# A mixture-of-experts layer behind LoRA adapters on one core: the ranks' place on TensorE, and the order of loads, fills and stores on SyncE's queue

## Chip, cores and metric

One core of one Trainium2 chip. The time is that of the device for one execution of the program, in microseconds (us); a figure without more said is the median of several executions. Less is better.

## What is computed

2048 tokens (8 batches of 256) of width 512, float32. Each batch has one adapter out of 8. Then each token goes to its two best experts out of 8:

```
y      = x @ W.T + s[a_b] * (x @ A[a_b].T) @ Bm[a_b].T      # a_b: the adapter of the batch
logits = y @ w_gate                                         # 8 experts
top_logits, top_idx = top_k(logits, 2);  weights = softmax(top_logits)
h      = silu(y @ wi_0[e]) * (y @ wi_1[e])                  # for each chosen expert e, M = 256
out    = x + sum over the two experts of  weight * (h @ wo[e])
```

## The kernel before

Products keep float32 accuracy by splitting: a value is cut into a high part (ScalarE, a cast) and the rest (VectorE, `low`, whole minus high), and each product is three matmuls (high by high, high by low, low by high).

**First part, y.** `base(b, j)` makes one 128-token block of `x @ W.T` (twelve matmuls of 128x512, in one of three PSUM banks), `first_product(b)` makes `x @ A.T` and the logits' share together, `turn_b(b)` turns the adapter's B into place (two matmuls into the one bank `ps_b`, which `copy_b(b)` on ScalarE must have emptied before the next `turn_b`), `delta(b)` adds the adapter's part and finishes the two blocks of a batch. `copy_y(tb)` on ScalarE then empties block tb into `y_sb`, and `store_y(tb)` on SyncE's queue stores it in DRAM (`y_rows`). `logits(b)` and VectorE's `choose(b)` pick two experts per token. `W` and `w_gate` are multiplied out early (L932 to L946), so the logits do not wait for y.

**Routing.** When all batches are chosen (`chosen_done`), two small matmuls (L985, L986, "the ranks") count how many entries of each expert come before each token. VectorE makes of them each entry's slot, then one-hot tables (`onehots_done`, L744). 32 matmuls (`ps_list`, L994) turn these into the list of tokens of each of 39 tiles of 128 entries (`list_done`), and VectorE makes the indices (`idx_g`, L777). VectorE also splits the first three loaded weight pairs between the tables and the indices.

**Second part, 39 tiles.** GpSimd gathers the tile's y rows by an indirect DMA (`gather`, four slots) and adds the result into `out` by another (`scatter`). A tile takes on TensorE 12 up products, 6 down products, and 6 transposes. Gathers 0 to 3 wait until as many groups of four y blocks are stored as their tile needs (`y_groups`, raised by `group_stored` on SyncE's queue); gather 4 waits for all four groups. `out` holds a copy of x (`start_out`) before the first scatter. `y_rows` is first filled with x for blocks 4 to 15 (`fill`), and stores of blocks 4 and up wait for the two fills.

**Weights of the experts.** Each expert comes as three loads of 512 KB ("pairs", `load_expert`) and each pair is split by ScalarE and VectorE (`split_pair`). Pairs 0 to 8 (experts 0 to 2) are split before the tile loop, the others inside its first steps, by a table:

```
LATE_PAIRS = {-1: (9,), 0: (10, 11), 1: (12, 13), 2: (14, 15), 3: (16, 17), ...
```

So step 1 of ScalarE splits pairs 12 and 13, which are expert 4's. ScalarE, VectorE, TensorE and SyncE's queue each take their work strictly in the order in which it is written; every cross-engine dependence is a semaphore wait written by hand. The order of the program is therefore the schedule. On SyncE's queue (L369 to L427) loads, fills, stores of y and copies of x into `out` stand in one list.

Of the kernel before, what the change touches and what calls it, by code (L numbers as in the profile page):

```python
# [90 lines left out]
def build(nc, xT, x, wT, w, a_all, b_rows, b_all, experts, consts, late_consts, zeros, out):  # L91
# [139 lines left out]
    def const(c, n, rows=P):  # L231
        return sconst[0:rows, c:c + n]
# [97 lines left out]
    with block:  # L330

        @block.sync
        def _(sp):
            def load_x(b):
                sp.dma_start(x_raw[b][:], xT[b]).then_inc(x_in[b], 16)
# [11 lines left out]
            def load_expert(e):  # L347
                for i in range(PAIRS):
                    load_pair(e, i)

            def store_y(tb):
                sp.wait_ge(y_copied, tb + 1)
                sp.dma_start(y_rows[tb * P:(tb + 1) * P, :], y_sb[:, tb % Y_SLOTS]).then_inc(y_stored[tb % Y_SLOTS], 16)

            def start_out(part):
                rows = slice(part * 2 * P, (part + 1) * 2 * P)
                sp.dma_start(out[rows, :], x[rows, :]).then_inc(out_is_x, 16)

            def fill(first, last):

                rows = slice(first * P, last * P)
                sp.dma_start(y_rows[rows, :], x[rows, :]).then_inc(y_filled, 16)
# [13 lines left out]
            sp.dma_start(w_nat[:], w).then_inc(w_nat_in, 16)  # L376
            sp.dma_start(b_nat[:], b_all).then_inc(b_nat_in, 16)
            sp.dma_start(a_raw[:], a_all).then_inc(a_in, 16)
            sp.dma_start(b_raw[:], b_rows).then_inc(b_in, 16)
            load_x(1)  # L380
# [3 lines left out]
            load_expert(0)  # L384
            store_y(0)
            store_y(1)
            fill(GROUP, 10)
            store_y(2)
            store_y(3)
            fill(10, BLOCKS)  # L390
            load_expert(1)
# [3 lines left out]
            start_out(0)  # L395
# [5 lines left out]
            start_out(1)  # L401
            start_out(2)
            start_out(3)
            store_y(8)
            store_y(9)
            start_out(4)
            start_out(5)
# [3 lines left out]
            start_out(6)  # L411
            start_out(7)
# [4 lines left out]
            load_expert(4)  # L417
# [3 lines left out]
            group_stored(3)  # L421
            sp.wait_ge(y_done, BLOCKS)
# [7 lines left out]
        def _(act):  # L430
# [41 lines left out]
            split_wt(3)  # L472
            act.wait_ge(a_in, 16)
# [3 lines left out]
            split_x(1)  # L477
# [26 lines left out]
            scale_xa(5)  # L504
            copy_y(2)
            copy_y(3)
            scale_xa(6)
            copy_b(4)
            scale_xa(7)
            copy_b(5)  # L510
# [3 lines left out]
            copy_b(6)  # L514
            copy_b(7)
# [57 lines left out]
        def _(dve):  # L573
# [53 lines left out]
            dve.wait_ge(a_hi_done, 1)  # L627
            low(a_cat[:, :, :, 1, :], a_raw[:], a_cat[:, :, :, 0, :]).then_inc(a_lo_done, 1)
# [7 lines left out]
            dve.wait_ge(b_hi_done, 1)  # L636
            low(b_hl[:, 1], b_raw[:], b_hl[:, 0]).then_inc(b_lo_done, 1)
            split_x(1)
            shape = [P, BATCHES, 2 * RANK]
            V.tensor_scalar(select_r[:, :, 2 * THIRD:4 * THIRD], mask[:].unsqueeze(2).to_broadcast([P, BATCHES, 2 * THIRD]), 0.0, None, ALU.mult)  # L640
            for g in (0, 1, 4):
                final = V.tensor_tensor(select_r[:, :, g * THIRD:(g + 1) * THIRD], mask[:].unsqueeze(2).to_broadcast(shape),
                                        const(C_SAME, 2 * RANK).unsqueeze(1).to_broadcast(shape), ALU.mult)
            final.then_inc(b_select, 1)
# [7 lines left out]
            V.tensor_copy(tile2[:], const(C_TILE2, 2 * TILES))  # L652
            split_x(2)
# [204 lines left out]
        def _(pe):  # L858
# [106 lines left out]
            first_product(5)  # L965
            delta(1)
            turn_b(4)
            logits(4)
            first_product(6)
            base(2, 0)  # L970
            logits(5)
            first_product(7)
            turn_b(5)
            logits(6)
            logits(7)
            base(2, 1)
            turn_b(6)
            delta(2)
            turn_b(7)
            base(3, 0)  # L980
# [5 lines left out]
            mm(ps_count, ones[:], all_chosen, start=True, stop=True).then_inc(rank_done, 1)  # L986
            base(3, 1)
# [121 lines left out]
```

## Time and profile before

| | |
|---|---|
| median of 3 runs | 286.69 us (286.51 to 287.22) |
| the profiled execution | 287.04 us |
| its span (first to last instruction) | 285.2 us |
| TensorE busy | 265.5 us (93%) |
| VectorE, ScalarE, GpSimd busy | 132.4, 128.7, 113.7 us |
| chain that ended last, by engine | PE 69%, DVE 12%, DMA 10%, ACT 2%, rest queues and issue |
| DMA traffic | 52.98 MB, mean 186 GB/s |

The profile calls TensorE PE, VectorE DVE, ScalarE ACT, GpSimd POOL and SyncE SP; SPq and POOLq are the queues that issue DMAs. All times inside the trace count from the start of the span. A row of a timeline gives start, length, engine, line, operation and, in brackets, how long the engine sat idle before it and what ended that wait. The program is one long stretch on TensorE: up to about 84 us the first part and the routing, from there the 39 tiles.

### The profile page before, as it was taken

The page shows a single profiled execution, that of the slowest core. Times are in us where ns is not written, and L with a number is a line of the kernel's source. Part 1 is how long each engine was busy: PE and PEld are TensorE (multiplying, and loading weights), DVE is VectorE, ACT ScalarE, POOL GpSimd, SP SyncE. Part 2 cuts the span into 40 slices and gives each one's busy share as a digit, 9 for nine tenths or more (in the row PEclk, how much of TensorE's full clock was granted, in tenths as well). Part 3 has the DMA queues.
Part 4 walks back from the last instruction along what each step waited for, and adds up shares of the span by engine and source line. Part 5 has one row for each costly group of instructions (what it writes and reads, how often), then busy time and mean ns, then how long its engine had stood idle before and what let it go on. Part 6 is the DMA issues. An engine that isn't in the chain of part 4 may idle for free.

```text
span 285.2 us, 4976 instructions
## 1 busy us (share of the span) xinstructions
PE 265.5 (93%) x1342; PEld 214.7 (75%) x1342; DVE 132.4 (46%) x297; ACT 128.7 (45%) x244; POOL 113.7 (40%) x93
## 2 busy tenths in 40 slices
PE   8989997997987987999999999999999999999980
PEld 3549896777866866888888888888888888888870
DVE  3295853699938776455232323232323232323210
ACT  5366855570527756545343434343434343434330
POOL 0033120000350675463556364556464646452333
PEclk9999999999999999999999999999999999999998
DMA  7995878985699799656485657475566565565255
GB/s 235 407 410 223 288 269 325 399 279 223 221 321 410 241 347 353 139 81 127 90 136 95 128 95 127 90 127 98 97 126 126 96 123 99 93 128 74 37 76 74
DMA packets 17574, 52.98 MB, mean 186 GB/s; under 512 B 2384, under 2 KB 2400, under 8 KB 17200
## 3 DMA queue, kind: packets, MB, share of 16 engines
q0 software_dynamic: 8848, 21.06, 39.7%
q1 hardware_dynamic: 8704, 31.62, 29.9%
q8 instruction: 14, 0.23, 0.3%
q14 instruction: 8, 0.07, 0.1%
HBM read 38.26 MB, written 22.28 MB: 212 GB/s over the span
## 4 chain that ended last, share of the span: by engine, by line
PE 69%; DVE 12%; DMA 10%; ACT 2%; issue 2%; SPq 2%; POOLq 1%; POOL 0%; ACTq 0%
PE bank L1012 17%; PE bank L1067 11%; PE bank L1069 11%; PE bank L1068 11%; PE bank L1051 5%; PE bank L880 4%; DMA out<-scaled,idx_s 3%; DVE weights L588 3%; DMA x_raw<-in_xT 3%; DMA yg<-y_rows,idx_g 3%; PE bank L1058 3%; PE bank L867 2%; PE bank L868 1%; DVE q_val L743 1%; PE bank L915 1%
## 5 line engine op out<-in xcount | busy, mean ns | idle before, releaser
L846 POOL DMA_INDIRECT out<-scaled,idx_s x39 | 62.6, 1606 | 76.8 <-ACT scaled L541 36.6
L833 POOL DMA_INDIRECT yg<-y_rows,idx_g x39 | 43.2, 1108 | 60.7 <-issue 48.9
L1067 PE MATMUL bank<-weights,yt_hi 128*128 x156 | 64.6, 414 | 0.0
L1069 PE MATMUL bank<-weights,yt_hi 128*128 x156 | 61.1, 391 | 0.0
L1068 PE MATMUL bank<-weights,yt_lo 128*128 x156 | 60.8, 389 | 0.0
L1012 PE MATMUL bank<-weights,it_hi 128*128 x160 | 55.1, 387 | 1.0 <-ACT scaled L541 0.8
L588 DVE TENSOR_TENSOR yt_lo<-bank,yt_hi 128x512 fp32r<-128x512 f32 x39 | 27.0, 691 | 56.7 <-ACT yt_hi L560 56.7
L560 ACT CAST yt_hi<-bank 128x512 fp32r<-128x512 f32 x39 | 22.9, 587 | 50.4 <-PE bank L1051 50.3
L555 ACT ACTIVATE inter<-bank 128x256 f32<-128x256 f32 x39 | 15.1, 386 | 51.5 <-PE bank L1069 51.5
L784 DVE TENSOR_TENSOR inter<-inter,bank 128x256 f32<-128x256 f32 x39 | 16.4, 420 | 47.0 <-ACT inter L555 47.0
L1012 PEld LDWEIGHTS bank<-weights,it_hi 128*128 128x128 f32 x160 | 29.8, 188 | 7.6 <-issue 1.7
L1069 PEld LDWEIGHTS bank<-weights,yt_hi 128*128 128x128 f32 x156 | 29.3, 188 | 6.7
L1068 PEld LDWEIGHTS bank<-weights,yt_lo 128*128 128x128 f32 x156 | 29.5, 189 | 4.9
L1067 PEld LDWEIGHTS bank<-weights,yt_hi 128*128 128x128 f32 x156 | 29.4, 188 | 4.7
L1012 PE MATMUL bank<-weights,it_lo 128*128 x80 | 30.7, 384 | 0.0
L588 DVE TENSOR_TENSOR weights<-raw,weights 128x1024 fp32r<-128x1024 f32 x24 | 28.3, 1219 | 4.4 <-ACT weights L455 4.4
L541 ACT ACTIVATE scaled<-bank,w_tile 128x512 f32<-128x512 f32 x38 | 26.4, 695 | 2.6 <-DMA out<-scaled,idx_s 1.6
L880 PE MATMUL bank<-wt_hi,x_hi 128*128 128x512 f32 x64 | 25.4, 410 | 1.6 <-DVE x_lo L588 1.2
L1051 PE MATMUL bank<-lconst,yg 128*128 128x128 f32 x156 | 23.6, 273 | 2.6 <-DMA yg<-y_rows,idx_g 2.6
L1051 PEld LDWEIGHTS bank<-lconst,yg 128*128 128x128 f32 x156 | 19.3, 141 | 8.4 <-DMA yg<-y_rows,idx_g 2.6
L880 PE MATMUL bank<-wt_hi,x_lo 128*128 128x512 f32 x64 | 25.0, 391 | 0.0
L880 PE MATMUL bank<-wt_lo,x_hi 128*128 128x512 f32 x64 | 25.0, 391 | 0.0
(152 smaller groups left out, 300.9 us busy)
## 6 DMA issues: line engine op xcount, KB each, us to landing
raw<-in_experts SPq DMA_DIRECT2D x24, 512.0 KB, 10.6
y_rows<-y_sb SPq DMA_DIRECT2D x16, 256.0 KB, 5.4
out<-in_x SPq DMA_DIRECT2D x8, 512.0 KB, 5.6
x_raw<-in_xT SPq DMA_DIRECT2D x7, 512.0 KB, 10.9
y_rows<-in_x SPq DMA_DIRECT2D x2, 1536.0 KB, 8.9
wt_raw<-in_wT SPq DMA_DIRECT2D x4, 256.0 KB, 4.0
w_nat<-in_w SPq DMA_DIRECT2D x1, 1024.0 KB, 7.9
yg<-y_rows,idx_g POOLq DMA_INDIRECT x39, 4.3
```

Of the source, the lines that this page charges most:

```text
L541: nc.scalar.activation(scaled[:, par], ps_o[par][:], ACT.Copy, scale=w_tile[:, i]).then_inc(t_scaled, 1)
L560: nc.scalar.copy(yt_hi[:, (par + 1) % 2], ps_yt[(par + 1) % 2][:].rearrange("p (k n) -> p k n", k=KD)).then_inc(t_yt_hi, 1)
L588: return V.tensor_tensor(out, whole, high.bitcast(F32), ALU.subtract)
L784: V.tensor_tensor(inter[:], inter[:], ps_h[(par + 1) % 2][:, M:2 * M], ALU.mult).then_inc(t_inter, 1)
L833: pool.indirect_dma_start(yg[:, s], None, y_rows, bass.IndirectOffsetOnAxis(idx_g[:, t:t + 1], 0)).then_inc(yg_in[s], 16)
L846: pool.indirect_dma_start(out, bass.IndirectOffsetOnAxis(idx_s[:, t:t + 1], 0), scaled[:, s], None, compute_op=ALU.add).then_inc(added[s], 16)
L880: mm(ps_y[tb % Y_RING][:], (x_lo if n == 2 else x_hi)[b][:, k, cols], (wt_lo if n == 1 else wt_hi)[:, k], start=(k == 0 and n == 0), stop= ...
L1012: return mm(out[:, cols], left, right[:, cols], start=(n == 0), stop=(n == 3 * KM - 1))
L1051: final = nc.tensor.transpose(ps_yt[(t + 1) % 2][:, k * P:(k + 1) * P], yg[:, s, k * P:(k + 1) * P], ident)
L1067: mm(ps_h[par][:], yt_hi[:, par, k], hi(e_up, k), start=(k == 0), stop=False)
L1068: mm(ps_h[par][:], yt_lo[:, par, k], hi(e_up, k), start=False, stop=False)
L1069: final = mm(ps_h[par][:], yt_hi[:, par, k], lo(e_up, k), start=False, stop=(k == KD - 1))
```

## The change

Only the order in which each engine's work is written changes; no operation is added or removed. Six moves:

- **x1 first.** The load of batch 1's x goes ahead of the three loads for A and B, and so do its splits on ScalarE and VectorE; VectorE's small setup work now stands ahead of all three.
- **B's products.** `turn_b(4)` to `turn_b(7)` move up, each by one place or two, and `base(2, 1)` is cut in two halves around `turn_b(7)`. On ScalarE `copy_b(4)` to `copy_b(7)` move ahead of the `copy_y` beside them.
- **Ranks.** The two rank matmuls go right behind `base(2, 1)`, ahead of `delta(2)`, `base(3, 0)`.
- **Fills.** Both fills go right behind expert 0's loads, ahead of every y store.
- **Copies of x into out.** All eight move up the queue, by two to seven y stores.
- **Expert 4.** Its three loads go from between the y stores 13 and 14 to behind `group_stored(3)`, that is behind the landing of all y stores.

SyncE's queue:

```diff
             sp.dma_start(w_nat[:], w).then_inc(w_nat_in, 16)
+            load_x(1)
             sp.dma_start(b_nat[:], b_all).then_inc(b_nat_in, 16)
             sp.dma_start(a_raw[:], a_all).then_inc(a_in, 16)
             sp.dma_start(b_raw[:], b_rows).then_inc(b_in, 16)
-            load_x(1)
             load_x(2)
...
             load_expert(0)
+            fill(GROUP, 10)
+            fill(10, BLOCKS)
             store_y(0)
             store_y(1)
-            fill(GROUP, 10)
+            load_expert(1)
+            start_out(0)
+            start_out(1)
             store_y(2)
             store_y(3)
-            fill(10, BLOCKS)
-            load_expert(1)
+            start_out(2)
+            start_out(3)
+            start_out(4)
             sp.wait_ge(y_filled, 32)
             store_y(4)
             store_y(5)
-            start_out(0)
...
             store_y(6)
             store_y(7)
-            start_out(1)
-            start_out(2)
-            start_out(3)
+            start_out(5)
+            start_out(6)
             store_y(8)
             store_y(9)
-            start_out(4)
-            start_out(5)
+            start_out(7)
             group_stored(1)
             store_y(10)
             store_y(11)
-            start_out(6)
-            start_out(7)
             sp.wait_ge(list_done, 1)
             load_expert(3)
             store_y(12)
             store_y(13)
-            load_expert(4)
             group_stored(2)
             store_y(14)
             store_y(15)
             group_stored(3)
+            load_expert(4)
             sp.wait_ge(y_done, BLOCKS)
```

ScalarE and TensorE:

```diff
             split_wt(3)
+            split_x(1)
             act.wait_ge(a_in, 16)
...
-            split_x(1)
             act.wait_ge(g8_done, 1)
...
             scale_xa(5)
+            copy_b(4)
             copy_y(2)
             copy_y(3)
             scale_xa(6)
-            copy_b(4)
+            copy_b(5)
             scale_xa(7)
-            copy_b(5)
+            copy_b(6)
+            copy_b(7)
             split_pair(0)
             copy_y(4)
             copy_y(5)
-            copy_b(6)
-            copy_b(7)
...
             first_product(5)
+            turn_b(4)
             delta(1)
-            turn_b(4)
             logits(4)
             first_product(6)
+            turn_b(5)
             base(2, 0)
             logits(5)
             first_product(7)
-            turn_b(5)
+            turn_b(6)
             logits(6)
             logits(7)
-            base(2, 1)
-            turn_b(6)
-            delta(2)
+            base(2, 1, (0, 1))
             turn_b(7)
-            base(3, 0)
+            base(2, 1, (2, 3))
             pe.wait_ge(setup_done, 1)
             pe.wait_ge(b_copied, BATCHES)
             pe.wait_ge(chosen_done, 1)
             all_chosen = chosen[:].rearrange("p t e -> p (t e)")
             mm(ps_rank, upper[:], all_chosen, start=True, stop=True)
             mm(ps_count, ones[:], all_chosen, start=True, stop=True).then_inc(rank_done, 1)
+            delta(2)
+            base(3, 0)
             base(3, 1)
```

On VectorE (not shown) the split of A, the split of B and `split_x(1)` trade places with the setup operations of L630 to L652.

On TensorE behind `base(2, 1)`, whose last two matmuls stand at the top (x_hi_64 and x_lo_65 are batch 2's x, x_hi_67 is batch 3's; L901 and L902 are `turn_b`, L908 `delta`, L984 and L985 the ranks in the new numbering); what stood before has a minus, what stands now a plus:

```order
 L880 MATMUL bank<-wt_lo,x_hi_64 128x512
 L880 MATMUL bank<-wt_hi,x_lo_65 128x512
-L901 MATMUL bank<-b_hl,select_r 96x512 [waits b_copied,b_select,b_lo_done]
-L902 MATMUL bank<-b_hl,select_r 96x512
+L984 MATMUL bank<-chosen,upper 128x128 [waits chosen_done,b_copied,setup_done]
+L985 MATMUL bank<-chosen,ones 128x128
 L908 MATMUL bank<-b_st,xa_st 128x512 [waits b_copied,xa_lo_done]
 L908 MATMUL bank<-b_st,xa_st 128x512
-L901 MATMUL bank<-b_hl,select_r 96x512 [waits b_copied,b_select,b_lo_done]
-L902 MATMUL bank<-b_hl,select_r 96x512
 L880 MATMUL bank<-wt_hi,x_hi_67 128x512 [waits y_copied,x_lo_done]
```

The two `turn_b` around `delta(2)` have gone up the order, and the ranks stand ahead of `delta(2)` and of the twelve matmuls of `base(3, 0)`, behind which they stood.

On SyncE's queue from the last y stores to expert 5's loads (raw_53, raw_54, raw_55 are experts 3, 4, 5):

```order
-L357 DMA out<-in_x 16x8192 x2
 L345 DMA raw_53<-in_experts 128x1024 [waits list_done]
 L345 DMA raw_53<-in_experts 128x1024 x2
 L353 DMA y_rows<-y_sb 128x512 [waits y_copied] x2
-L345 DMA raw_54<-in_experts 128x1024 x3
 L353 DMA y_rows<-y_sb 128x512 [waits y_stored3,y_stored2,y_stored0,y_stored1,y_copied]
 L353 DMA y_rows<-y_sb 128x512 [waits y_copied]
-L345 DMA raw_55<-in_experts 128x1024 [waits y_stored3,y_stored2,y_stored0,y_stored1,xa_done,y_done]
+L345 DMA raw_54<-in_experts 128x1024 [waits y_stored3,y_stored2,y_stored0,y_stored1]
+L345 DMA raw_54<-in_experts 128x1024 x2
+L345 DMA raw_55<-in_experts 128x1024 [waits xa_done,y_done]
```

Ahead of the last two y stores only expert 3's loads are left, and expert 4's first load now waits for all y stores to land.

On SyncE's queue at the start (x_raw_63 is batch 1's x):

```order
 L376 DMA w_nat<-in_w 128x2048
-L377 DMA b_nat<-in_b_all 128x512
-L378 DMA a_raw<-in_a_all 128x512
-L379 DMA b_raw<-in_b_rows 128x512
 L335 DMA x_raw_63<-in_xT 128x1024
+L378 DMA b_nat<-in_b_all 128x512
+L379 DMA a_raw<-in_a_all 128x512
+L380 DMA b_raw<-in_b_rows 128x512
```

Batch 1's x is now ahead of three loads of 256 KB.

## Rows read from the trace of the kernel before

**Rows 1.** Stretches: us, busy PE, PEld, DVE, ACT, POOL; PEclk, DMA share, GB/s

```profile
20.00:24.00 4.00, 3.70 (x35) 2.98 (x34) 4.00 (x10) 2.41 (x5) 0.41 (x1) 1.00 1.03 410
24.00:28.00 4.00, 4.00 (x35) 3.87 (x34) 1.61 (x9) 2.94 (x8) 1.79 (x4) 1.00 0.32 128
...
120.00:140.00 20.00, 20.00 (x102) 16.70 (x101) 10.02 (x17) 10.31 (x20) 10.32 (x8) 1.00 0.58 102
```

**Rows 2.** Timeline of PE, 16 to 114 us: start, length, what, idle before

```profile
17.68 0.50 PE L880 MATMUL bank<-wt_hi,x_hi 128*128 128x512 f32 x1 [1.20 <-DVE x_lo L588]
...
21.62 0.67 PE L946 MATMUL bank<-g_all,select 128*32 128x8 f32 x16 [0.30 <-DVE g_all L655]
...
48.08 0.44 PE L901 MATMUL bank<-b_hl,select_r 128*96 128x512 f32 x1 [1.51 <-ACT b_st L465]
...
51.31 0.23 PE L985 MATMUL bank<-chosen,upper 128*128 128x128 bf16 x1
...
65.61 3.04 PE L994 MATMUL bank<-q_val,r_eq 128*128 128x195 bf16 x32 [2.01 <-DVE r_eq L727]
...
84.45 0.63 PE L1051 MATMUL bank<-lconst,yg 128*128 128x128 f32 x4 [0.66 <-DMA yg<-y_rows,idx_g]
86.13 0.66 PE L1051 MATMUL bank<-lconst,yg 128*128 128x128 f32 x4 [1.05 <-DMA yg<-y_rows,idx_g]
...
101.33 0.66 PE L1051 MATMUL bank<-lconst,yg 128*128 128x128 f32 x4 [0.86 <-DMA yg<-y_rows,idx_g]
...
113.65 0.44 PE L1058 MATMUL bank<-lconst,inter 128*128 128x128 f32 x2 [1.02 <-DVE inter L784]
```

**Rows 3.** The chain that ended last: start, length, what

```profile
6.37 8.83 DMA x_raw<-in_xT
15.22 1.05 ACT x_hi L442
16.30 1.32 DVE x_lo L588
...
75.63 8.69 DMA yg<-y_rows,idx_g
...
99.01 9.89 DMA out<-scaled,idx_s
```

**Rows 4.** Timeline of DVE: the choice of the experts done

```profile
45.01 0.29 DVE L691 TENSOR_TENSOR chosen<-onehot 128x128 bf16<-128x128 f32 x1
```

**Rows 5.** Timeline of ACT: last two y copies, step 1's splits, step 4's scaling

```profile
83.60 1.07 ACT L461 COPY y_sb<-bank 128x512 f32<-128x512 f32 x2 [4.88 <-PE bank L908]
...
91.91 2.00 ACT L455 CAST weights<-raw 128x1024 fp32r<-128x1024 f32 x2
...
108.97 0.69 ACT L541 ACTIVATE scaled<-bank,w_tile 128x512 f32<-128x512 f32 x1 [1.59 <-DMA out<-scaled,idx_s]
```

**Rows 6.** Timeline of POOL: gather 4

```profile
94.53 1.64 POOL L833 DMA_INDIRECT yg<-y_rows,idx_g x1 [11.49 <-SPq L367]
```

**Rows 7.** DMAs issued at 72.3, 79.95, 84.65, 93.88, 94.5 us: KB, us to landing

```profile
y_rows<-y_sb SPq DMA_DIRECT2D x1, 256.0 KB, 2.0
...
raw<-in_experts SPq DMA_DIRECT2D x1, 512.0 KB, 11.2
...
y_rows<-y_sb SPq DMA_DIRECT2D x1, 256.0 KB, 9.0
...
raw<-in_experts SPq DMA_DIRECT2D x1, 512.0 KB, 3.9
...
raw<-in_experts SPq DMA_DIRECT2D x1, 512.0 KB, 4.8
```

**Rows 8.** DMA issues of the whole span: KB each, median us to landing

```profile
y_rows<-y_sb SPq DMA_DIRECT2D x16, 256.0 KB, 5.4
...
y_rows<-in_x SPq DMA_DIRECT2D x2, 1536.0 KB, 8.9
...
out<-scaled,idx_s POOLq DMA_INDIRECT x39, 4.9
```

More of the change, by code:

```diff
@@ L626, in _ @@
             split_wt(3)
-            dve.wait_ge(a_hi_done, 1)
-            low(a_cat[:, :, :, 1, :], a_raw[:], a_cat[:, :, :, 0, :]).then_inc(a_lo_done, 1)
             dve.wait_ge(const_in, 16)
@@ L635, in _ @@
             chain(V.tensor_copy(gate[:], const(C_GATE, EXPERTS, ROWS).unsqueeze(1).to_broadcast([ROWS, BATCHES, EXPERTS])))
[L636 to L644, printed above, removed]
             shape = [AROWS, BATCHES, ADAPTERS]
@@ L652, in _ @@
             V.tensor_copy(tile2[:], const(C_TILE2, 2 * TILES))
+            shape = [P, BATCHES, 2 * RANK]
+            V.tensor_scalar(select_r[:, :, 2 * THIRD:4 * THIRD], mask[:].unsqueeze(2).to_broadcast([P, BATCHES, 2 * THIRD]), 0.0, None, ALU.mult)
+            for g in (0, 1, 4):
+                final = V.tensor_tensor(select_r[:, :, g * THIRD:(g + 1) * THIRD], mask[:].unsqueeze(2).to_broadcast(shape),
+                                        const(C_SAME, 2 * RANK).unsqueeze(1).to_broadcast(shape), ALU.mult)
+            final.then_inc(b_select, 1)
+            split_x(1)
+            dve.wait_ge(a_hi_done, 1)
+            low(a_cat[:, :, :, 1, :], a_raw[:], a_cat[:, :, :, 0, :]).then_inc(a_lo_done, 1)
+            dve.wait_ge(b_hi_done, 1)
+            low(b_hl[:, 1], b_raw[:], b_hl[:, 0]).then_inc(b_lo_done, 1)
             split_x(2)
```

## The prediction

> **What bounds the kernel now.** I read the stretches first, then TensorE's timeline with its waits, then the chain, then the landing times of single DMAs.
>
> The stretches say that TensorE is the engine to follow: over 120 to 140 us it is busy for all 20 us, and the whole loop of tiles runs like that [rows 1]. What is saved ahead of the steady loop therefore comes off the end one for one. What can be saved is TensorE's idle time, since its work stays the same. TensorE's timeline lists it [rows 2]: 1.20 and 0.30 us at the front, 1.51 at 48 us for an emptied bank of B, 2.01 at 65.6 us for the one-hot tables, 0.66 and 1.05 for the first two gathers, 0.86 for gather 4, and 1.02 at 113.65. The granted clock is 1.00 in all three stretches of rows 1, the full level of 2.4 GHz, so shorter gaps should leave the clock where it is.
>
> The chain shows why these waits exist: a load, two splits, later a gather of 8.69 us and a scatter of 9.89 us [rows 3]. The landing times show that DMAs late in the first part lie in a queue: a y store lands in 2.0 us when little is ahead of it and in 9.0 us behind experts 3 and 4 [rows 7].
>
> **The change part by part.** All sums are against the profiled execution, 287.04 us; it lies 0.35 us over the median of the runs, inside their spread of 0.71.
>
> *x1 first.* Its load is issued at 6.37 us and lands at 15.2 [rows 3]. It moves past three loads of 256 KB, together 768 KB, 1.9 us at the 410 GB/s at which the DMAs ran on [rows 1]. So x1 lands at 13.3, is split by ScalarE (1.05) and VectorE (1.32) [rows 3], and is ready by 15.8. TensorE wants it at 17.68 - 1.20 = 16.48 [rows 2]. The 1.20 goes. The 0.30 behind it (L946) waits for a VectorE operation queued behind the split of x2; that split stood behind setup work which now lies in VectorE's idle time before x1, so the 0.30 goes too. What is late next: A and B land 1.2 us later and GpSimd's first two A tiles come about 1 us later, but they are wanted only when L946 has ended, at 22.2 - 1.5 = 20.7 us. **1.50 us saved.**
>
> *B's products.* With `copy_b` ahead of `copy_y` on ScalarE and the `turn_b` calls apart, each bank copy has a first product or half a base ahead of the next `turn_b`; from 48.08 to 51.31 TensorE did one `turn_b` and a whole base [rows 2], 3.2 us, so half a base is about 1.3; a copy out of a bank takes 0.54, half of ScalarE's 1.07 for two [rows 5]. **1.51 saved.** The y copies behind them slip by at most two bank copies, and the base that needs their bank comes later than that.
>
> *Ranks.* TensorE had reached 46.57 (48.08 - 1.51) with `base(2, 1)`, one `turn_b` and `delta(2)` done [rows 2]. Now `turn_b(7)` stands in place of `delta(2)`, of the same two matmuls' length, so it reaches the ranks at 46.57 - 1.50 = 45.1 instead of 51.31. The choice of the experts is complete at 45.30 [rows 4]; the logits come 1.5 earlier at the front and one `turn_b` later (two matmuls, at most 0.44 each [rows 2]), so it is complete by 44.7. The ranks wait for nothing, with 0.4 us in hand, and start 6.2 us earlier. VectorE's work on them follows: the tables, ready at 65.6, come at 59.4. TensorE, which stood at the list since 65.61 - 2.01 = 63.60 [rows 2], reaches it at 63.60 - 1.50 - 1.51 = 60.6. **2.01 saved**, with 1.2 us in hand. Gather 0 starts 6.2 us earlier too, at 69.4 instead of 75.63 [rows 3].
>
> *First two gathers.* TensorE ends the first part at 83.79 - 5.02 = 78.8. Gather 0, even at its old 8.69 us, lands at 78.1. But ScalarE still has two y copies, 83.60 to 84.67 [rows 5], ahead of the first split of a tile, and they come with TensorE; before, the transposes began at 84.45 and ended at 85.08. I take 0.45 of the 1.71 us of these two waits; none and 0.66 are the ends, since the rest is the first tile's own pass through ScalarE and VectorE. **0.45 saved.** The loop starts 5.47 us earlier.
>
> *Fills and copies of x into `out`.* They cost no engine but SyncE's queue, which waits anyway. From 24 us the DMAs fall from 410 to 128 GB/s [rows 1], so the fills use free time. Even one after the other at 8.9 us each [rows 8] they are through by 44 us. The first y store lands behind them; the first copy that needs its slot comes behind `delta(2)`, at 45.6. The cover is 1.6 us; gone, each microsecond more costs one on ScalarE and about as much on TensorE.
>
> *Expert 4 behind the stores.* Before, the last y store was issued at 84.65, took 9.0 us, and gather 4 waited 11.49 us for it, to 94.53 [rows 6, 7]. Now the store goes out at 79.6, with only expert 3's loads and two y stores close ahead of it, and these move up with TensorE. At 2.0 us it lands at 81.6; at the median of 5.4 [rows 8], at 85.0. I stay near 2.0, since that row is of a queue with little ahead. Gather 4 then starts at 82.5, and even with 8.69 us it is there at 91.2; TensorE wants it at 101.33 - 0.86 - 5.47 = 95.0. **0.86 saved.** The price: expert 4's loads are issued behind that landing, at about 81.9. ScalarE splits them in step 1, before at 91.91 to 93.91 [rows 5], now wanted at 86.4 and 87.4. The first load after such a landing took 3.9, the second landed 5.4 after the first's issue (94.5 + 4.8 - 93.88) [rows 7]: 85.8 and 87.3. That is just in time, with nothing in hand but some 0.3 us in VectorE and TensorE behind. ScalarE waits in order, so each microsecond more stops the silu of the next tile and with it TensorE. If these loads queued as expert 4's did before, they would take 11.2. I charge **0.30 lost**, the stores at about 2.6 us.
>
> *Scatter 0.* It stood on GpSimd behind the late gathers and took 9.89 us among experts 5 to 7 [rows 3]; ScalarE waited 1.59 for it [rows 5], TensorE 1.02 [rows 2]. It is issued earlier now, but still among loads. Between 0 and 1.02; I take **0.40 saved**, since the row nearest to it is the scatter among loads.
>
> The Trainium skill, "DMA: Bandwidth & Descriptors", section "Queues, rings and completion order", says that each DMA engine alternates between the queues that have work, packet by packet. By that a scatter beside loads would lose about what its own 256 KB take once more, an estimated 0.6 us, and the whole 1.02 would be saved: 280.0 instead of 280.6. The 9.89 beside a median of 4.9 [rows 3, 8] speaks against so mild a sharing.
>
> **Sum:** 1.50 + 1.51 + 2.01 + 0.45 + 0.86 - 0.30 + 0.40 = 6.43, so 280.6 against the profiled execution, 280.3 against the median. I give **280.4 us**.
>
> **The rivals.**
>
> *Scatters are hindered little by the loads.* If scatter 0 takes the 4.9 us of rows 8 rather than 9.89, the full 1.02 is saved and the time is 279.8. For it: it starts earlier, when fewer gathers are under way. Against: three more loads are then in the queue.
>
> *Expert 4 comes too late.* The stores land in the median 5.4 us, the second pair at 90.7; ScalarE waits 3.3 us, TensorE 3.0, of which 0.3 is charged: 283.3. For it: experts' loads and stores share one queue, and there is no slack. Against: what filled the queue then (expert 4, two copies of x) is gone from ahead of the stores.
>
> *The same wait, large enough to turn the sign.* If the stores still take 9.0, the second pair lands at 94.3, TensorE loses 6.5 and the time is 286.9, no change. If the loads too take 11.2 as before, it lands at about 100.5, TensorE loses 12.8 and the time is 293, slower. It turns at a landing of about 94.5. For it: both durations are in rows 7. Against: both were measured with the DMAs full, and the queue is emptier in that stretch now.
>
> *The ranks wait.* TensorE now stands at them directly behind `base(2, 1)`. If the choice or the last bank copy is 2 us later than I think, the wait takes the place of the one removed, TensorE loses 1.6 and the time is 282.2; with 6.0 us between 45.30 and 51.31 before, the trace has no such case. This is also how the change would fail to do what it says.
>
> **How the numbers follow.** My forecast has 0.67, mild scatters 0.08, expert 4 late 0.12, the ranks' wait 0.05, no change 0.04, slower 0.04. The range is 279.0 to 283.4: below, all ends together (0.66 instead of 0.45, no charge for expert 4, 1.02 for the scatter, 0.35 of spread), above, expert 4 late. What it leaves out, no change and slower and the far sides, is under 2 in 10. About 0.3%, 0.86 us, is what a measurement of this kernel can tell from no change. Faster by more has 0.92 (the first four), within it 0.04, slower 0.04.
>
> **What would show it.** Right: no wait of TensorE before L880 at 16.5 us, none at 46 to 48, the ranks at about 45, the 32 list matmuls at 60 to 61 without a wait, gather 0 at about 69.4 and gather 4 at about 82.5, the loop's first transposes near 79, and then the same 120 to 140 us pattern without idle time. Wrong: ScalarE waiting for expert 4's loads (`raw`) at 86 to 88 us, the last y stores landing in more than 3 us, a wait at the ranks, or ScalarE waiting for `y_stored` before a y copy. My forecast is wrong if one of these costs over 2 us, or if the waits removed come back in the first ten tiles.

## The result, and the profile after the change

The changed kernel takes 278.88 us (median of 4 runs, 278.77 to 279.24), beside 286.6 for the kernel before on the same chip: a ratio of 0.9728, with a 95% interval of 0.9711 to 0.9745. The forecast was 280.4, with a range of 279.0 to 283.4. The direction was as forecast, and the waits that were said to go went; the saving was larger, and the time lies 0.12 us below the range. The profiled execution took 278.96 us with a span of 277.1, against 287.04 and 285.2: 8.08 us saved where the sum had 6.43.

TensorE's timeline after the change (the matmuls of the list and of the loop stand one line lower in the file, so L994 is now L995 and L1051 is L1052; the ranks are now L984), as in [rows 2], with the transposes of tiles 4 and 7 (L1052 at 94.32 and 110.09):

```profile
16.48 0.50 PE L880 MATMUL bank<-wt_hi,x_hi 128*128 128x512 f32 x1
...
20.05 0.67 PE L946 MATMUL bank<-g_all,select 128*32 128x8 f32 x16
...
44.88 0.23 PE L984 MATMUL bank<-chosen,upper 128*128 128x128 bf16 x1
...
59.92 0.39 PE L880 MATMUL bank<-wt_hi,x_lo 128*128 128x512 f32 x1
60.15 3.04 PE L995 MATMUL bank<-q_val,r_eq 128*128 128x195 bf16 x32
...
80.57 0.49 PE L1068 MATMUL bank<-weights,yt_hi 128*128 x1 [1.07 <-DVE yt_lo L588]
...
85.16 0.44 PE L1059 MATMUL bank<-lconst,inter 128*128 128x128 f32 x2 [1.14 <-DVE inter L784]
...
94.32 0.60 PE L1052 MATMUL bank<-lconst,yg 128*128 128x128 f32 x4
95.37 0.44 PE L1059 MATMUL bank<-lconst,inter 128*128 128x128 f32 x2 [0.44 <-DVE inter L784]
...
105.66 0.44 PE L1059 MATMUL bank<-lconst,inter 128*128 128x128 f32 x2 [0.48 <-DVE inter L784]
...
110.09 0.60 PE L1052 MATMUL bank<-lconst,yg 128*128 128x128 f32 x4
```

The waits of 1.20, 0.30, 1.51, 2.01 and 0.86 us of [rows 2] are gone. Between the front and the loop TensorE waits for nothing; in the first tiles four waits are left. L880 starts at 16.48 us, just when TensorE was said to want it; L946 has come from 21.62 to 20.05, the ranks from 51.31 to 44.88 (45.1 forecast), the list from 65.61 to 60.15 (60.6).

The rows of the kernel before that this needs beside [rows 2] are the last matmul ahead of the list, the one ahead of tile 4's transposes, and tile 7's:

```profile
63.22 0.39 PE L880 MATMUL bank<-wt_hi,x_lo 128*128 128x512 f32 x1
...
100.08 0.39 PE L1012 MATMUL bank<-weights,it_hi 128*128 x1
...
118.09 0.60 PE L1051 MATMUL bank<-lconst,yg 128*128 128x128 f32 x4
```

Tile 7 starts 8.00 us earlier. From there on next to nothing is won or lost (8.08 us at the end): the stretches, as in [rows 1], show TensorE busy throughout from 120 to 140 us, at a granted clock of 1.00 as before, and the DMAs at 529 and 364 GB/s in the free time after 24 us.

```profile
24.00:28.00 4.00, 4.00 (x31) 3.65 (x30) 1.64 (x8) 3.00 (x8) 1.08 (x2) 1.00 1.31 529
28.00:40.00 12.00, 12.00 (x73) 10.41 (x72) 7.96 (x37) 8.22 (x17) 2.80 (x5) 1.00 0.95 364
120.00:140.00 20.00, 20.00 (x104) 16.79 (x102) 7.29 (x14) 8.86 (x19) 10.73 (x9) 1.00 0.64 111
```

GpSimd's timeline answers to [rows 6]; the rows are gather 0, gather 4 and scatter 0:

```profile
69.46 1.43 POOL L833 DMA_INDIRECT yg<-y_rows,idx_g  x1 [33.33 <-issue]
...
82.83 1.63 POOL L833 DMA_INDIRECT yg<-y_rows,idx_g  x1 [6.22 <-SPq L367]
...
92.28 1.65 POOL L846 DMA_INDIRECT out<-scaled,idx_s  x1 [5.31 <-ACT scaled L541]
```

ScalarE's scaling that waited for scatter 0 in [rows 5] now stands without a wait:

```profile
100.98 0.69 ACT L541 ACTIVATE scaled<-bank,w_tile 128x512 f32<-128x512 f32 x1
```

Single DMAs answer to [rows 7, 8], columns as there: the fills issued at 12.45 and 13.6 us, the last two y stores from 78.75 on, expert 4's first load at 82.12, and scatter 0:

```profile
y_rows<-in_x SPq DMA_DIRECT2D x1, 1536.0 KB, 19.5
...
y_rows<-in_x SPq DMA_DIRECT2D x1, 1536.0 KB, 22.8
...
y_rows<-y_sb SPq DMA_DIRECT2D x2, 256.0 KB, 2.7
...
raw<-in_experts SPq DMA_DIRECT2D x1, 512.0 KB, 3.4
...
out<-scaled,idx_s POOLq DMA_INDIRECT x1, 8.6
```

Gather 4 starts 11.7 us earlier (82.5 forecast). The last y stores land in 2.7 us (2.6 taken). Expert 4's first load lands at 85.5, and ScalarE's splits of step 1 stand at 85.90 without a wait, so the 0.30 charged for them was not paid. The fills take 19.5 and 22.8 us instead of the 8.9 of [rows 8], but are through at 36.4 us, ahead of the 44 allowed.

### The profile page after: what moved, and what is told of

The parts are those of the page before. It is cut to its first block, busy times and chain, and to the rows that moved or that the text cites. A ratio compares the mean times of both kernels' runs of the same rounds, so it can differ in the third digit from the quotient of the medians.

```text
span 277.1 us, 4975 instructions
## 1 busy us (share of the span) xinstructions
PE 263.9 (95%) x1342; PEld 214.7 (77%) x1342; DVE 132.4 (48%) x297; ACT 128.5 (46%) x244; POOL 111.6 (40%) x93
## 4 chain that ended last, share of the span: by engine, by line
PE 89%; DVE 4%; ACT 3%; DMA 1%; issue 1%; POOLq 1%; SPq 0%; ACTq 0%
PE bank L1013 18%; PE bank L880 16%; PE bank L1068 12%; PE bank L1070 12%; PE bank L1069 12%; PE bank L1052 5%; PE bank L1059 3%; DVE weights L588 3%; PE bank L867 2%; DMA wt_raw<-in_wT 1%; PE bank L868 1%; PE bank L908 1%; PE bank L932 1%; PE bank L995 1%; PE bank L915 1%; ACT weights L455 1%
## 5 line engine op out<-in xcount | busy, mean ns | idle before, releaser
L846 POOL DMA_INDIRECT out<-scaled,idx_s x39 | 61.9, 1587 | 80.7 <-ACT scaled L541 41.5
L880 PE MATMUL bank<-wt_hi,x_hi 128*128 128x512 f32 x64 | 25.0, 402 | 1.2 <-ACT wt_hi L438 1.2
L880 PE MATMUL bank<-wt_hi,x_lo 128*128 128x512 f32 x64 | 25.1, 392 | 0.0
L880 PE MATMUL bank<-wt_lo,x_hi 128*128 128x512 f32 x64 | 25.0, 391 | 0.0
L455 ACT CAST weights<-raw 128x1024 fp32r<-128x1024 f32 x24 | 24.8, 1062 | 0.0
L1052 PE MATMUL bank<-lconst,yg 128*128 128x128 f32 x156 | 23.5, 273 | 0.1
```

The source lines that it names most:

```text
L455: nc.scalar.copy(hi(e, 2 * i, 2), loaded(e, 2 * i, 2)).then_inc(w_hi_done, 1)
L846: pool.indirect_dma_start(out, bass.IndirectOffsetOnAxis(idx_s[:, t:t + 1], 0), scaled[:, s], None, compute_op=ALU.add).then_inc(added[s], 16)
L880: mm(ps_y[tb % Y_RING][:], (x_lo if n == 2 else x_hi)[b][:, k, cols], (wt_lo if n == 1 else wt_hi)[:, k], start=(k == 0 and n == 0), stop= ...
L1052: final = nc.tensor.transpose(ps_yt[(t + 1) % 2][:, k * P:(k + 1) * P], yg[:, s, k * P:(k + 1) * P], ident)
```

## The experiments

Twelve kernels ran, three groups of four, each group on one chip beside the kernel before. Two of them are the changed kernel itself, as the yardstick of the second and of the third group. The first group (`u_x1`, `u_rank`, `u_sp`, `u_e4`) has none; its times are set beside the 278.88 above, and its ratios beside 0.9728. A difference of a few tenths of a microsecond is read from the starts in the traces, not from these times.

**x1 behind A and B again** (`u_x1`). VectorE's setup work stays where the change put it.

```diff
-            load_x(1)
             sp.dma_start(b_nat[:], b_all).then_inc(b_nat_in, 16)
             sp.dma_start(a_raw[:], a_all).then_inc(a_in, 16)
             sp.dma_start(b_raw[:], b_rows).then_inc(b_in, 16)
+            load_x(1)
```

(ScalarE's and VectorE's `split_x(1)` go back behind A and B in the same way.)

> The changed kernel with x1 again behind A and B, on SyncE's queue and in ScalarE's and VectorE's order (VectorE's setup work stays ahead). Theory 1, a microsecond of TensorE's wait ahead of the loop is a microsecond at the end and costs some 0.16 us more than the idle time printed, since the next matmul no longer overlaps the one before: waits of about 1.2 and 0.3 us come back before L880 and L946, 278.9 + 1.6 = 280.5. Rival, the start is hidden behind a later wait (the gathers of the loop or the tables): under 279.4.

279.67 us (279.33 to 280.09), ratio 0.9755 [0.9720, 0.9789]: between the two theories, and by the time alone not clear of the change. TensorE's timeline has one wait at the front:

```profile
16.88 0.50 PE L880 MATMUL bank<-wt_hi,x_hi 128*128 128x512 f32 x1 [0.80 <-DVE x_lo L588]
...
20.47 0.67 PE L946 MATMUL bank<-g_all,select 128*32 128x8 f32 x16
```

Batch 1's x on its way, from the chain, as in [rows 3]:

```profile
6.45 8.05 DMA x_raw<-in_xT
```

From L936, ahead of the wait (at 15.05 us here, 15.51 with the change, 15.44 before), to L946 it takes 5.42 us, against 4.54 with the change and 6.18 before. So of the front's 1.64 us the place of the load and of its splits is worth 0.88. The other 0.76 has two parts. From L880 to L946 it takes 3.94 us before, 3.59 here and 3.57 with the change: these 0.35 are the wait of 0.30, gone with VectorE's setup. The other 0.41 lies ahead of L880 and is not VectorE's order, since before and here alike VectorE takes up x1 within 0.04 us of ScalarE's split. There the load landed 8.05 us after its issue instead of 8.83 [rows 3]; why it did in this execution is not shown.

**Ranks behind delta(2) and base(3, 0) again** (`u_rank`).

```diff
+            delta(2)
+            base(3, 0)
             pe.wait_ge(setup_done, 1)
             ...
-            delta(2)
-            base(3, 0)
             base(3, 1)
```

> The changed kernel with delta(2) and base(3, 0) again ahead of the ranks; B's products stay spread. The ranks then start at about 48.1 instead of 44.9 us, the one-hot tables come at about 62.3, and TensorE, which reaches the list at 60.15, idles about 2.0 us there. Theory 1 (a wait costs its idle time and about 0.16 us more): 281.1. Theory 2 (it costs the idle time alone): 280.9. Rival, gather 0 (3.2 us later, at 72.7) becomes the bound of the loop's start as well: 281.5 or more, with a wait of TensorE for yg at the first transposes.

280.70 us (280.48 to 282.68), ratio 0.9809 [0.9760, 0.9857]. TensorE's timeline:

```profile
59.72 0.39 PE L880 MATMUL bank<-wt_hi,x_lo 128*128 128x512 f32 x1
62.12 3.04 PE L995 MATMUL bank<-q_val,r_eq 128*128 128x195 bf16 x32 [2.01 <-DVE r_eq L727]
```

The wait of 2.01 for VectorE's one-hot tables is back to the hundredth. The next start after an L880 matmul is otherwise 0.23 us later; here it is 2.40 later, so the wait costs 2.17, not 2.01. The times, 1.8 us over the change, cannot tell the two theories apart, which differ by 0.2; the starts can: from L936 to tile 7 it takes 2.16 us more than with the change. The clock does not fall behind the wait:

```profile
62.00:66.00 4.00, 3.88 (x37) 3.70 (x38) 3.65 (x16) 0.00 (x0) 0.00 (x0) 1.00 0.11 37
```

**B's products late and together** (`u_turnb`, third group). This is not quite the order before: there `delta(2)` stood between `turn_b(6)` and `turn_b(7)`, here they follow each other, with the ranks right behind.

```diff
             first_product(5)
+            delta(1)
             turn_b(4)
-            delta(1)
...
             first_product(6)
-            turn_b(5)
             base(2, 0)
...
             first_product(7)
-            turn_b(6)
+            turn_b(5)
             logits(6)
             logits(7)
-            base(2, 1, (0, 1))
+            base(2, 1)
+            turn_b(6)
             turn_b(7)
-            base(2, 1, (2, 3))
```

> The changed kernel with B's products back in one piece behind the first products 6 and 7, all else as in the change. Theory (a removed wait gave its printed idle and some 0.16 us of lost overlap): TensorE waits again for ScalarE's copies of B's transposes, 1.5 us printed in one or two waits between 40 and 50 us of the span, and the program takes 1.6 to 1.8 us more, 280.1 to 280.6. Rival (x1 ahead of A and B has already taken this wait along, or moved it): the copies arrive before TensorE asks, under 0.5 us of wait, and the time stays within 0.4 us of the changed kernel's.

281.68 us (280.85 to 283.73), ratio 0.9811 [0.9767, 0.9854]; the changed kernel beside it:

> The changed kernel itself, as the yardstick of this group. Both theories: 278.4 to 278.9 us.

278.77 us (278.36 to 281.97), ratio 0.9721 [0.9669, 0.9772]. So the edit costs 2.9 us, more than either theory had. The waits in TensorE's timeline:

```profile
41.38 0.61 PE L915 MATMUL bank<-gate,xl 112*128 112x8 f32 x4 [0.70 <-ACT xl L449]
...
46.09 0.44 PE L901 MATMUL bank<-b_hl,select_r 128*96 128x512 f32 x1 [0.76 <-ACT b_st L465]
...
47.48 0.22 PE L983 MATMUL bank<-chosen,upper 128*128 128x128 bf16 x1 [0.72 <-issue]
...
64.40 3.04 PE L994 MATMUL bank<-q_val,r_eq 128*128 128x195 bf16 x32
```

The 1.5 us that the theory named came at `turn_b` and at the ranks (0.76 + 0.72; the ranks wait for the last copy of B, which ScalarE ends at 47.38), with a third wait of 0.70 ahead of them. Against the changed kernel of this group, with L936 put at the same time (15.40 here, 15.98 there), the ranks are 47.48 against 45.33 and so 2.73 us late for 2.18 us of printed idle. The list (64.40 against 60.61) is 4.37 late: another 1.6 us, without a wait. The stretches tell why (columns as in [rows 1]):

```profile
40.00:48.00 8.00, 5.83 (x30) 4.25 (x29) 2.88 (x18) 3.10 (x6) 0.00 (x0) 1.00 0.93 374
48.00:52.00 4.00, 4.00 (x12) 3.13 (x11) 3.62 (x16) 3.29 (x6) 0.00 (x0) 0.57 0.63 214
```

After the three waits the granted clock is at its lower level, 1.2 GHz, for most of 48 to 52 us: 12 matmuls instead of the 19 of the changed kernel. This execution is one of the longer ones of its kernel (283.01). The mean granted clock of a whole run is on record for all six: 0.987 in the two longest, 0.992 to 0.993 in three, 0.998 in the shortest (280.85). So the runs did not all lose the clock to the same degree, and how much of the 2.9 us is clock is not shown.

**SyncE's queue as before, from expert 0 on** (`u_sp`): fills, copies of x, expert 1 and expert 4 in their old places; the other moves stay. (The copies of x had moved up by two to six y stores.)

```diff
             load_expert(0)
-            fill(GROUP, 10)
-            fill(10, BLOCKS)
             store_y(0)
...
             store_y(13)
+            load_expert(4)
             group_stored(2)
...
             group_stored(3)
-            load_expert(4)
```

> The changed kernel with SyncE's queue as before from expert 0's loads on (fills, copies of x into out, experts 1 and 4 in their old places); x1 first, the ranks and B's products as changed. Theory 1, the queue's order is worth the 2 us that the loop's first ten tiles gave: gather 4 comes as late against TensorE as before, 280.5 to 281.5. Rival, the order on TensorE alone carries the gain, since everything on the queue moves up with it: 279.0 to 279.4.

280.48 us (280.36 to 280.58), ratio 0.9777 [0.9743, 0.9810]: as theory 1 had it. Of TensorE's waits:

```profile
80.42 0.49 PE L1068 MATMUL bank<-weights,yt_hi 128*128 x1 [0.50 <-DVE yt_lo L588]
...
94.85 0.66 PE L1052 MATMUL bank<-lconst,yg 128*128 128x128 f32 x4 [0.52 <-DMA yg<-y_rows,idx_g]
...
104.48 0.49 PE L1013 MATMUL bank<-weights,it_hi 128*128 x1 [0.54 <-DVE it_lo L588]
107.59 0.44 PE L1059 MATMUL bank<-lconst,inter 128*128 128x128 f32 x2 [1.03 <-DVE inter L784]
...
111.99 0.60 PE L1052 MATMUL bank<-lconst,yg 128*128 128x128 f32 x4
```

and ScalarE's wait for the scatter, as in [rows 5]:

```profile
102.91 0.69 ACT L541 ACTIVATE scaled<-bank,w_tile 128x512 f32<-128x512 f32 x1 [1.98 <-DMA out<-scaled,idx_s]
```

The scatter itself, first on GpSimd and then with its time to landing:

```profile
93.09 2.12 POOL L846 DMA_INDIRECT out<-scaled,idx_s  x1 [0.30 <-issue]
...
out<-scaled,idx_s POOLq DMA_INDIRECT x1, 9.7
```

Gather 4 starts at 89.33, and what [rows 2, 5] showed from gather 4 on is back: the wait for gather 4, ScalarE's for scatter 0, and with it TensorE's 1.03 and a 0.54. From the first product to tile 7 it takes 31.57 us, with the change 29.52. The queue's order is worth 2.05 us there, and the waits for gather 4 (0.69 by the starts) and for the scatter (1.37) are its content. The first two gathers show nothing of it: from the list to the first product it takes 20.43 us, with the change 20.42.

**Only expert 4 back between the y stores** (`u_e4`).

```diff
             store_y(13)
+            load_expert(4)
             group_stored(2)
...
             group_stored(3)
-            load_expert(4)
```

> The changed kernel with expert 4's loads again between the y stores 13 and 14. Theory 1, expert 4's place is what frees the last stores: they land in about 9 us instead of 2.7, gather 4 starts at about 88.5 instead of 82.8, and TensorE waits 1 to 2 us for it and for scatter 0 behind it: 280 to 281. Rival, the queue is empty enough by then through the copies and fills that moved up: stores land in under 6 us, gather 4 by 86 us, no wait, 278.9 within 0.3.

278.15 us (277.96 to 279.16), ratio 0.9694 [0.9661, 0.9728]: no slower than the change, as the rival said. Gather 4 starts 3.7 us later, and still in time:

```profile
86.56 0.95 POOL L833 DMA_INDIRECT yg<-y_rows,idx_g  x1 [9.88 <-SPq L367]
```

TensorE wants gather 4 at 94.4 and does not wait. Scatter 0 lands a little later (8.9 us, ScalarE waits 0.27 for it), and TensorE's last wait in the first tiles is 0.80 instead of 0.48. Once the fills and the copies of x are out of the way, the place of expert 4 is worth at most those 0.3 us.

**Expert 4 behind the stores, all else of the queue as before** (`u_mid`, second group): the edit of `u_sp` without its last two pieces.

> The changed kernel with the fills, the copies of x into out and expert 1's loads in their old places on SyncE's queue; expert 4 stays behind the y stores, x1 stays first. Undoing this and expert 4's place together brought back waits in the loop and some 1.9 us; undoing expert 4's place alone, 0.3. Theory 1, it is the copies of x into out (two of them late, 1 MB just ahead of expert 3) that delay expert 3, the gathers and stores: with them late alone the loop's first gathers wait about 0.6 us again, stores 14 and 15 land in 4 to 5 us, and expert 4 behind them is late for step 1 by 1 to 2 us: 1.5 to 3 us over the changed kernel of this group. Rival, each move alone is enough to free the queue: within 0.5 us of it.

283.44 us (281.99 to 283.73), ratio 0.9863 [0.9801, 0.9924]; the changed kernel beside it:

> The changed kernel once more, beside the others of this group on one chip, as their reference: 278.9 within 0.8.

278.42 us (278.13 to 279.23), ratio 0.9708 [0.9653, 0.9763]. The loss of 5.0 us is more than either theory had. In `u_mid` the expert's loads are issued at 84.09, ScalarE waits 3.20 for the first, and TensorE's timeline shows:

```profile
88.98 0.60 PE L1052 MATMUL bank<-lconst,yg 128*128 128x128 f32 x4
92.55 0.69 PE L1059 MATMUL bank<-lconst,inter 128*128 128x128 f32 x2 [2.97 <-DVE inter L784]
```

One wait of 2.97, but tile 4 is 5.9 us late against the changed kernel of the group (99.64 against 94.09, with L936 0.36 earlier). The stretches hold the other half:

```profile
88.00:92.00 4.00, 1.57 (x10) 1.09 (x8) 2.29 (x2) 3.19 (x5) 0.28 (x1) 0.94 0.94 300
92.00:96.00 4.00, 3.46 (x9) 2.80 (x10) 2.74 (x5) 2.15 (x4) 2.54 (x2) 0.50 1.02 404
96.00:100.00 4.00, 4.00 (x16) 3.20 (x15) 1.65 (x2) 0.86 (x2) 0.71 (x1) 0.70 1.05 360
```

A granted clock of 0.50 over 3.46 busy us, and of 0.70 over the next 4, loses 1.7 + 1.2 us. The first gathers cost nothing here (20.42 us from the list to the first product); what is late is expert 4, as theory 1 had it. So this move alone loses part of what the others win: it needs the freed queue.

**Expert 5 ahead of expert 4** (`e4_later`), to make expert 4 later still.

```diff
             group_stored(3)
-            load_expert(4)
             sp.wait_ge(y_done, BLOCKS)
             sp.wait_ge(xa_done, BATCHES)
-            for e in range(5, EXPERTS):
+            load_expert(5)
+            load_expert(4)
+            for e in range(6, EXPERTS):
```

> The changed kernel with expert 5's three loads ahead of expert 4's behind the y stores. Expert 4's first pair then lands some 8 to 11 us after 82.1 instead of 3.4, its second a microsecond or two later. ScalarE wants them at 85.9 and 86.9 in step 1. Theory 1 (ScalarE's order carries the wait to TensorE one for one): ScalarE waits 5 to 8 us, TensorE idles that less about 0.3 us, and the time is 4 to 7 us over the changed kernel of this group. Rival (VectorE and TensorE have a step in hand): under 2 us over it.

286.76 us (286.27 to 288.63, 10 runs), ratio 1.0002 [0.9970, 1.0034]: the whole gain is gone, 8.3 us over the changed kernel of the group and so beyond the 4 to 7 of theory 1, whose chain of waits it shows. TensorE:

```profile
96.93 0.69 PE L1060 MATMUL bank<-lconst,inter 128*128 128x128 f32 x2 [7.15 <-DVE inter L785]
```

and its clock in the stretches behind:

```profile
96.00:100.00 4.00, 3.07 (x9) 2.49 (x10) 2.90 (x5) 2.89 (x5) 2.16 (x2) 0.50 1.03 410
100.00:104.00 4.00, 4.00 (x17) 3.21 (x16) 1.79 (x3) 0.38 (x1) 1.10 (x1) 0.78 0.74 211
```

Tile 4 starts at 103.59, 9.5 us later than in the changed kernel of the group: the wait and 2.4 us of clock (half of 3.07, and 0.22 of 4).

**Three tries at the waits that are left** (1.14 at 85.16, 0.44, 0.48). In all three expert 3's pairs are split ahead of the loop; `pre3` does this alone, `pre3_e4` with expert 4 between the y stores, `pre3_e4b` also with one pair in each of steps 0 and 1.

```diff
-EARLY_PAIRS = 3 * PAIRS
-LATE_PAIRS = {-1: (9,), 0: (10, 11), 1: (12, 13), 2: (14, 15), ...
+EARLY_PAIRS = 4 * PAIRS
+LATE_PAIRS = {1: (12, 13), 2: (14, 15), ...
```

(The lines are cut; on ScalarE the three calls of `split_pair` go behind `copy_y(13)`.)

> The changed kernel with expert 3's three pairs split ahead of the loop, by ScalarE behind copy_y(13) (it idles there 4.9 us) and by VectorE in its 5.2 us idle before the loop, instead of in steps -1 and 0. The wait of 1.14 us before the first transposes of inter (VectorE's product stands behind the splits of pairs 10 and 11) goes to about 0.5, and the first tile's pass loses nothing. Theory: 0.7 to 1.2 us under the changed kernel of this group. Rival, the waits of 0.44 and 0.48 behind it grow by as much, since TensorE meets the same splits of steps 2 to 4 earlier: within 0.3 us of it.

> The changed kernel with expert 3's three pairs split ahead of the loop and expert 4's loads issued between stores 13 and 14. Theory (the wait of 1.14 us in front of the second step's act is ScalarE's two splits of step 0, and the loads of expert 4 were what ate the gain when the splits alone were moved): that wait falls below 0.6, no wait of ScalarE for raw loads of expert 4 is left, and the program takes 0.6 to 1.2 us less than the changed kernel, 277.4 to 278.1. Rival (ScalarE has no room left in the loop, the same work only waits elsewhere): the printed waits between 78 and 110 us add up to as much as in the changed kernel, some 3.1 us, and the time is within 0.3 us of it.

> As pre3_e4, but the splits freed by the early ones are spread: one pair in step 0, one in step 1, two in each of steps 2 to 4 as before. Theory: ScalarE has one split less in steps 0 and 1, where TensorE waits for it, so both waits (1.14 and 0.44 in the changed kernel) shrink to under 0.5 together, and the time is 0.6 to 1.4 us under the changed kernel's, 277.2 to 278.1. Rival (TensorE waits there for VectorE's low halves, which ScalarE doesn't set): the waits stay at 1.1 and 0.4 and the time within 0.3 us.

278.16 us (277.64 to 278.61), ratio 0.9683 [0.9628, 0.9738]; 278.26 (277.37 to 280.27), 0.9681 [0.9643, 0.9719]; 278.20 (277.77 to 278.36), 0.9678 [0.9643, 0.9713]. None is clear of the change (278.42 and 278.77 beside them), though all six runs of `pre3_e4b` lie at or below the shortest of the changed kernel in its group (278.36): a gain of 0.2 to 0.6 us is possible there. From L936 to tile 7 it takes 94.24 us, the changed kernel 94.48. TensorE's waits in `pre3_e4b`:

```profile
84.56 0.44 PE L1062 MATMUL bank<-lconst,inter 128*128 128x128 f32 x2 [0.49 <-DVE inter L787]
...
94.71 0.66 PE L1055 MATMUL bank<-lconst,yg 128*128 128x128 f32 x4 [0.83 <-DMA yg<-y_rows,idx_g]
```

The 1.14 fell to 0.49 as expected: it was the two splits of step 0. But it was VectorE's part of them, not ScalarE's. With the change ScalarE has the silu ready at 84.00, and VectorE takes up the product with it only behind its two splits:

```profile
82.42 2.35 DVE L588 TENSOR_TENSOR weights<-raw,weights 128x1024 fp32r<-128x1024 f32 x2
84.69 0.41 DVE L784 TENSOR_TENSOR inter<-inter,bank 128x256 f32<-128x256 f32 x1
```

In `pre3_e4b` a wait for gather 4 stands where there was none. Gather 4 starts at 86.69, as in `u_e4` (86.56), where expert 4 stands between the stores too; TensorE, counted from L936, now comes to it 0.65 us sooner than there, and has to wait. ScalarE also waits for expert 3's raw loads ahead of the loop (0.92 here, 2.12 in `pre3_e4`, 1.04 in `pre3`); the last two y copies are no later for it here (78.18, with the change 78.14). (The 280.27 of `pre3_e4` is its profiled execution, in which the wait for gather 4 is 2.07 and the granted clock 0.59 over 96 to 100 us.) In `pre3`, where expert 4 stays behind the stores, ScalarE waits 1.11 for an expert's load in the loop instead, and TensorE 1.26. The idle time only moves.

## Why the prediction fell short

Between starts on TensorE (before against after), each term can be measured without the idle times that the profile prints in brackets:

| term | predicted | measured | from |
|---|---|---|---|
| x1 first | 1.50 | 1.64 | L936 to L946: 6.18, 4.54 |
| B's products, ranks and list | 3.52 | 3.89 | L946 to the list: 43.99, 40.10 |
| first gathers, gather 4 | 1.31 | 1.55 | list to tile 4: 35.72, 34.17 |
| expert 4 | -0.30 | 0 | no wait for its loads |
| scatter 0 | 0.40 | 0.99 | tile 4 to tile 7: 16.76, 15.77 |
| sum | 6.43 | 8.07 | |

**The step that failed first** is the reading that "what can be saved is TensorE's idle time", with each wait taken at its printed idle. The profile models the end of a matmul; what it records is the start. An L880 matmul is printed as 0.39 us long, but in a row the next one starts 0.23 us after it, so 0.16 us of the printed length lies under its successor. Behind a wait it does not, and the printed idle is short by that much. At the list, before: 65.61 - 63.22 - 0.23 = 2.16 lost for 2.01 printed. At tile 4: 101.33 - 100.08 - 0.23 = 1.02 for 0.86. In `u_rank` 2.17 for 2.01. In `u_turnb` 2.73 for three waits of 2.18 in all. At the front it was less: from L936 to L880 it took 2.24 us before and 0.97 after, 1.27 lost for 1.20, and from L880 to L946 0.37 for 0.30. The terms that were taken at printed idle (x1, B's products with the ranks, gather 4) gave 0.14 + 0.37 + 0.16 = 0.67 us more than the sum had. The first two gathers, an estimate of their own, gave 0.54 for 0.45.

The Trainium skill, "TensorE: Matmul & The Clock Gate", Part 2, "Step-by-step: what each phase is for", says that the drain of a matmul overlaps the next one, which is why a stream of them is faster than the time of a single one suggests. From its formulas for warm bf16 matmuls ("Single matmul latency" and "Back-to-back issue gap") one of 512 columns would be an estimated 379 ns long and 216 apart, a difference of 0.16 us. The starts here are 0.23 us apart, which agrees; the printed 0.39 is a modelled length and confirms nothing by itself. The second of these sections also gives a much shorter distance for sustained streams, which the starts here do not show.

**The second is the size of the scatter's term.** I took 0.40 between 0 and 1.02, holding the scatter's landing time among loads at the 9.89 us it had before [rows 3]. It was not mild sharing, but it was shorter: 8.6 us. The scatter went out 6.7 us earlier (99.01, 92.28) and so landed 8.0 earlier, at 100.9. ScalarE wanted its slot 6.4 us earlier (107.38, 100.98). Of ScalarE's wait of 1.59 us some 1.3 thus went with the shorter landing and 0.3 with the start, and nothing was in hand. `u_sp` says the same: there the scatter went out only 0.8 us later than with the change, but took 9.7, and the wait is 1.98. In both kernels with the long landing the scatter followed gathers 4 to 6 at once, because these were late; with the change it comes 6 us behind gather 6. So "when fewer gathers are under way", the point for the rival of little hindered scatters, fits, although the rival's 4.9 us did not occur; no run changes this alone. On TensorE the 1.02 went, and the 0.42 and 0.16 ahead of it (1.60 printed), and 0.44 and 0.48 came in their place: 0.68 less printed, with one wait fewer, and 0.99 by the starts.

**The third is the 0.30 for expert 4.** The first two loads took 3.4 and 4.3 us and landed at about 85.5 and 87.0, just as the splits came to them (85.90 and some 86.9). I had 85.8 and 87.3, just in time too, and charged for having nothing in hand; nothing was needed.

The rest held in the main. x1 landed by 13.1 (13.3), the choice was complete at 44.2 (44.7), the ranks waited for nothing, the y copies for no slot, the fills were through in time. VectorE's setup gave the 0.30 it was said to (0.35, `u_x1`). One cause was told wrongly: expert 4's new place was given the gain at gather 4, which `u_e4` gets without it: the fills and copies of x are what had to leave. The rival of a late expert 4 is real, though it did not occur: `u_mid` shows it at 283.4, where 283.3 had been worked out, but by 3 us of wait and another 3 of clock, not by 3 of wait on top of smaller gains. With 7.15 us of wait it takes the whole gain, as the rival on the other side said of 6.5.

The range missed because its low end put together the favourable ends of three terms (the first gathers, expert 4, the scatter) and 0.35 of spread, but held x1, B's products, the list and gather 4 at their printed idle, and these gave 0.67 more. The result came near the low end because the terms for expert 4 and the scatter both fell out at their favourable ends. (Taken from the forecast of 280.4, the stated ends give 278.9, not 279.0.)

## What to carry to other kernels

Cost a removed wait by starts, not by printed idle: the start behind it, less the last start ahead of it, less the usual distance; here that adds 0.07 to 0.16 us a wait, 8% to the longest of those removed and a quarter to the shortest of them. Where a DMA's completion holds an engine, ask when it is issued, and what else is under way by then: its landing time need not stay what it was. Moves in one queue are tested together and apart: here one of them is worth next to nothing on top of the others and loses without them.

## What the runs showed of the hardware

- A wait of TensorE can cost nearly twice its length: in `u_mid` 5.9 us for 2.97. The granted clock stood at 0.50 (1.2 GHz) from the end of that wait to about 98 us, some 5.6 us of work; after 7.15 us idle (`e4_later`) it stood there from 96 to 101 us; after three waits of 0.70 to 0.76 with matmuls between them (`u_turnb`) from 49 to 51, and after 2.07 us in `pre3_e4` from 96 to 98. After the waits of 2.01 us, in the kernel before and in `u_rank`, it stayed at 1.00 (2.4 GHz). What separates these cases is left open.
- Scatter 0 (256 KB) took 9.9 and 9.7 us to land where it started 1.3 us after gather 6 (the kernel before, `u_sp`), 8.6 to 9.3 at 1.7 to 2.9 us (three runs), 8.1 to 9.1 at 5.8 to 7.5 us (eight runs), and 6.8 at 13 us (`e4_later`). Other DMAs under way differ between these runs as well, so the cause is open.
- Two fills of 1.5 MB, at 7.7 and 10.1 us when two y stores stood between them, took 19.5 and 22.8 us when issued together behind expert 0's loads. They cost nothing here, since the first y store that waits for them is issued at 46.16.
